# Adding a residual by TensorE's identity product instead of VectorE, ahead of the last norm

## The edit

TensorE multiplies the identity by `x_own[:, j, :]` into `proj_bank(j)`, between the two halves of the projection and in place of three warming matmuls. ScalarE copies each completed bank to `x_own[:, j, :]`, ahead of the instruction that has the Silu table loaded. VectorE waits for the copy and makes only the square sum. The wait for `own_biased` moves from VectorE to TensorE, and TensorE waits for both copies before it warms in a bank that one of them reads.

```diff
@@ norm_stats (VectorE)
                         if kind == "mlp":
-                            own_residual(j)
+                            dve.wait_ge(own_x, j + 1)
                         st(v.tensor_tensor_reduce(out=xn[z][:, j, :], in0=src, in1=src, scale=1.0 / D, scalar=RMS_EPS, op0=M, op1=AD,
                                                   accum_out=nrm[:, z, 1, j:j + 1]))
@@
-            def own_residual(j):
-
-                add_own(j, proj_bank(j), j + 1)
-                dve.wait_ge(own_x, j + 1)
@@
-            dve.wait_ge(own_biased, 1)
             norm("mlp", 0)
@@ scalar
                 a.activation(u_k[0][:, KD - 1, j * P:(j + 1) * P], last_part_bank(j), ACT.Copy).then_inc(u_ready, 1)
+            for j in range(OT):
+                act.wait_ge(own_out_ready, j + 1)
+                a.activation(x_own[:, j, :], proj_bank(j), ACT.Copy).then_inc(own_x, 1)
             a.activation(warm[:, :], zeros_bf[:, 0:1], ACT.Silu)
@@ tensor
                 nc.tensor.transpose(last_out_bank(j), pv_sb[:, j * P:(j + 1) * P], ident[:, :]).then_inc(out_last, 1)
-            keep_warm(WARM_TAIL[1], BU_BANK)
+            pe.wait_ge(own_biased, 1)
+            for j in range(OT):
+                mm(proj_bank(j), ident[:, :], x_own[:, j, :], start=False, stop=False, skip_group_check=True)
@@
             ins.then_inc(tr_ready, 1)
+            pe.wait_ge(own_x, OT)
             keep_warm(WARM_TAIL[4], FF_OUT)
```

## The computation

```python
# layer 0: y + gate_a * S5(ln(y) mod), then y + gate_ff * FF(ln(y) mod)      (2, 1024, 256), fp32
# layer 1, of which the end matters here:
x = x + gate_msa[:, None, :] * (attn_out @ proj_w + proj_b)
h = _rms(x) * (1.0 + scale_mlp[:, None, :]) + shift_mlp[:, None, :]      # x * rsqrt(mean(x*x) + 1e-6)
mlp = jax.nn.silu(h @ w1_w) * (h @ w3_w) @ w2_w
x = x + gate_mlp[:, None, :] * mlp
```

## Baseline

| | us |
|---|---|
| median of 3 runs | 207.71 (207.25 to 207.9) |
| the profiled execution: time / span of the slowest core | 207.67 / 205.9 |
| busy in the span: TensorE, VectorE, ScalarE, GpSimd | 191.4, 154.6, 117.3, 73.8 |
| spans of the 8 cores | 205.0 to 205.9 |

### One profiled run, no edit

How to read it: one execution, slowest core, us unless ns; L and a number is a source line. 1 busy time by engine, 2 the same in 40 slices (tenths; PEclk the granted TensorE clock), 3 DMA queues, 4 the chain that set the end, 5 groups by cost and what they waited for, 6 DMA issues and landing times.

```text
span 205.9 us, 3778 instructions; the slowest of 8 cores (205.0 to 205.9 us)
## 1 busy us (share of the span) xinstructions
PE 191.4 (93%) x1378; PEld 135.4 (66%) x1378; DVE 154.6 (75%) x368; ACT 117.3 (57%) x196; POOL 73.8 (36%) x112
## 2 busy tenths in 40 slices
PE   8997889799999999999997997979999999999994
PEld 2456678578999699699683744435455455544993
DVE  4989998856888568979897899999998959117121
ACT  6055964348618748734985676246585678863120
POOL 5128101568997757416825645006000000001000
DMA  4999995000000000064028046780000000000001
GB/s 84 279 310 301 319 296 188 23 0 0 2 5 0 0 3 0 0 120 87 0 47 158 5 86 118 166 255 3 1 3 0 0 3 1 3 0 2 3 0 51
DMA packets 19586, 15.04 MB, mean 73 GB/s; under 512 B 13488, under 2 KB 17008, under 8 KB 19568
## 3 DMA queue, kind: packets, MB, share of 16 engines
q1 hardware_dynamic: 19568, 14.80, 27.0%
HBM read 11.38 MB, written 0.26 MB: 57 GB/s over the span
## 4 chain that ended last, share of the span: by engine, by line
PE 47%; DVE 29%; issue 9%; POOL 6%; ACT 6%; DMA 1%; POOLq 0%; SPq 0%; DVEq 0%; ACTq 0%
DVE pmax L1258 7%; PE P L2029 6%; PE P L1721 5%; PE P L2016 5%; PE P L1974 4%; PE P L1803 3%; PE P L1816 3%; PE P L1788 3%; PE P L1775 3%; PE P L2159 2%; POOL nrm L606 2%; PE P L1711 2%; PE P L1833 2%; DVE s_buf L1171 2%; DVE bn L842 1%
## 5 line engine op out<-in xcount | busy, mean ns | idle before, releaser
L1258 DVE TENSOR_REDUCE pmax<-P 128x1 f32<-128x512 f32 x64 | 40.3, 681 | 3.4 <-PE P L1974 3.2
L1676 ACT ACTIVATE s_buf<-P 128x1024 f32<-128x1024 f32 x32 | 31.0, 1021 | 13.7 <-PE P L2016 13.7
L1721 PE MATMUL P<-zeros_bf 128*128 128x512 bf16 x97 | 27.3, 415 | 1.3 <-DVE zeros_bf L939 1.0
L1974 PE MATMUL P<-work,q_st 96*128 96x512 bf16 x64 | 20.5, 382 | 2.9 <-DVE pmax L1258 1.2
L1816 PE MATMUL P<-w_hi,h_hi 128*128 128x256 f32 x64 | 19.2, 299 | 0.0
L1487 ACT ACTIVATE s_buf<-P,small 128x256 f32<-128x256 f32 x32 | 13.4, 469 | 9.5 <-PE P L1788 5.2
L1721 PEld LDWEIGHTS P<-zeros_bf 128*128 128x128 bf16 x97 | 9.9, 106 | 13.1 <-issue 4.3
L1816 PE MATMUL P<-w_hi,h_lo 128*128 128x256 f32 x64 | 18.1, 283 | 0.0
L1816 PE MATMUL P<-w_lo,h_hi 128*128 128x256 f32 x64 | 18.1, 283 | 0.0
L2029 PE MATMUL P<-s_buf,v_all 128*32 128x256 f32 x256 | 17.1, 385 | 0.2 <-ACT s_buf L1676 0.2
L1495 ACT ACTIVATE h_hi<-s_buf 128x512 fp32r<-128x512 f32 x16 | 9.8, 628 | 12.5 <-PE P L1816 12.3
(11 more groups left out here) (257 smaller groups left out, 427.5 us busy)
## 6 DMA issues: line engine op xcount, KB each, us to landing
v_all<-in_L_cond_W SPq DMA_DIRECT2D x2, 1024.0 KB, 18.0
work<-in_L_cond_adaln_w SPq DMA_DIRECT2D x1, 1536.0 KB, 23.7
s_buf<-in_L_cond_w_w SPq DMA_DIRECT2D x2, 640.0 KB, 8.3
work<-in_L_cond_Wm SPq DMA_DIRECT2D x1, 768.0 KB, 10.3
w_qkv<-in_L_cond_qkv_w SPq DMA_DIRECT2D x1, 768.0 KB, 13.3
s_buf<-in_L_cond_w_w SPq DMA_DIRECT2D x1, 704.0 KB, 5.0
x_tok<-in_x SPq DMA_DIRECT2D x2, 256.0 KB, 5.1
work<-in_L_cond_Wm SPq DMA_DIRECT2D x1, 512.0 KB, 5.4
```

The costliest lines, as they stand in the source:

```text
L1258: v.tensor_reduce(out=pmax[:, m, hd, t, half:half + 1], in_=bank, axis=AX.X, op=ALU.max).then_inc(bank_used, 1)
L1676: a.activation(probs[:, b % PROBS, :], (P01, P23)[b % 2][:, :], ACT.Exp).then_inc(p_ready, 1)
L1721: mm(bank, zeros_bf[:, :], zeros_bf[:, :].unsqueeze(1).to_broadcast([P, BANK // P, P]), start=True, stop=True)
L1974: return mm(bank, q_st[0:SP_ROWS, h, t * P:(t + 1) * P], k_st[0:SP_ROWS, h, half * BANK:(half + 1) * BANK], start=True, stop=True)
```

## Expected

Every later instruction was taken to wait, through the second norm, for the stretch from the last attention product. Sum: -0.38 + 0.05 + 0.05 = -0.28 us against 207.71 us, forecast 207.4 us, no measurable change, range 206.9 to 207.9 us.

## On the chip

Run time stayed within half a per cent, down by 0.21%.

| | before | after |
|---|---|---|
| median of 16 runs, us | 207.77 | 207.31 |
| ratio | | 0.9979 (95%: 0.9971 to 0.9988) |
| profiled execution: time / span, us | 207.67 / 205.9 | 207.38 / 205.6 |
| VectorE / ScalarE busy, us | 154.6 / 117.3 | 153.8 / 118.0 |

The account below looks back on a forecast made before the run.

Parts of the forecast that it names:

- The copy takes the add's place one to one, so the first square sum starts no sooner: Before the second norm: ScalarE's copy (0.39 us) lasts about as long as VectorE's add (0.42 us); first square sum near 185.75.
- The second square sum starts 0.38 us sooner, held by ScalarE's second copy: Before the second norm: second copy overlaps first square sum, runs 185.72 to 186.11; second square sum near 186.16, not 186.54.
- the two charges of 0.05 us: Set against the 0.38 us saved before the second norm: 0.05 us for the identity products, 0.05 us for one more handover.
- The identity products are mostly hidden; 0.05 us charged: On TensorE before project: products (about 0.85 us) replace warming matmuls (about 0.64 us); transpose slips 0.2 us, mostly absorbed; 0.05 charged.
- One more handover between engines, 0.05 us: Before the second norm: the change adds one more handover between engines, charged at 0.05 us.
- ScalarE's table load has room behind the copies: On ScalarE: the 1.28 us load moves to about 186.1 to 187.4, still ahead of its next use at 188.94.
- The way to the other side that was named: On ScalarE: load placed ahead of the copies holds the first 0.8 us back, ending near 208.2 us; slower overall given 0.14.

## Afterwards

### Why the prediction was right, and where its sum was off

The main cause of the 0.44 us is that the second tile's evacuation (the copy of the finished bank to `x_own`) now runs on ScalarE while VectorE makes the first tile's square sum. Shown by taking away only that overlap: with the first square sum made to wait for both copies, the root (GpSimd's power -1/2 behind the square sums) began 0.44 us later than in the changed kernel, and the kernel took 207.58 us, ratio 1.0004 to the kernel before, as if nothing had been changed. With VectorE making the copies itself and TensorE still making the sums, the kernel took 207.66 us, ratio 1.0001.

The forecast was 207.4 us, called no measurable change by a bound of 0.3%, from a sum of -0.28 us. Measured were 207.31 us and -0.44 us (0.25 to 0.60). The change is under the bound, but it could be measured: the interval of the ratio, 0.9971 to 0.9988, leaves out 1. In the traces the gain is 0.38 us: the root begins 5.41 us after the start of the last attention product before, and 5.03 us after it now. Times such as 4.10 us below are counted from that start too, and those such as 184.53 from the start of the span (core 0 before, core 4 after). Point by point:

- *The copy takes the add's place one to one, so the first square sum starts no sooner.* Held but for 0.07 us: it starts at 4.17 us, against 4.10 before. ScalarE's copy took 0.38 us, VectorE's add 0.42 us. With the identity products left out it started at 4.10 us again, so the 0.07 us are theirs.
- *The second square sum starts 0.38 us sooner, held by ScalarE's second copy.* This is the term that was mis-sized. The distance from the first square sum to the second was forecast to shrink by 0.38 us, from 0.79 to 0.41; it shrank by 0.44 us, to 0.35. The second did not wait for its copy, since 0.35 us is also their distance where that copy had been done for 0.25 us or more (0.36 us with the first square sum waiting for both copies, 0.35 us with the table load ahead of them). What ends last there is VectorE itself. That the second square sum began almost where it was forecast, at 4.52 us against 4.51, is luck: the forecast of its place left out the two charges of 0.05 us that its sum then added, and with them it would have been 4.61 us.
- *The identity products are mostly hidden; 0.05 us charged.* Measured 0.07: with the products left out and the three warming matmuls back, the first copy started at 3.55 us in place of 3.62. The mechanism was half as argued. The transposes slipped by 0.18 us and `project` still started on time, as forecast, but its four records took 1.11 us in place of 1.03. All of that lies between the first record and the second, 0.30 us apart (184.53 and 184.83) where they had been 0.22 apart (184.56 and 184.78). The trace has one difference ahead of it: the first weight load of `project`, which had begun 0.19 us ahead of its matmul, now began 0.02 us ahead. The likely reading is that the matmul had time in hand and the weight load had not; it is not shown, as no run moved the weight load alone.
- *One more handover between engines, 0.05 us.* The handover cost more and came to nothing net. From the copy's end to the square sum's start passed 0.17 us, where add to square sum had taken 0.04, which is 0.13 us more. But the copy is 0.04 us shorter than the add, and ScalarE began to read the bank 0.09 us sooner than VectorE had (3.55 against 3.64, with the same TensorE work). That these cancel was not foreseen.
- *ScalarE's table load has room behind the copies.* Held: it ran 186.08 to 187.36 and ScalarE's next work on data was at 188.55. The way to the other side that was named, the load ahead of the copies, was real as a mechanism and not what happened: written in that order, the kernel took 207.96 us, ratio 1.0013, with the root 0.78 us later than in the changed kernel (0.8 had been named, with 208.2 us).

So the sum in the trace is -0.44 for the overlap, +0.07 for the products and 0 for the handover and what cancels it, which is -0.37 against the -0.38 read directly; the rest is rounding. Against the forecast's -0.28 the overlap gave 0.06 us more, the handover cost 0.05 less and the products 0.02 more. Between -0.38 and the timed -0.44 lies less than the interval's half width of 0.18 us, and nothing in the traces asks for another cause.

VectorE gained nothing from doing a copy in place of an add: its copy out of PSUM took 0.42 us, as did its add. The Trainium skill ("VectorE: DVE Perf Modes", section "Why PSUM operands drop a tier") says that an fp32 operand in PSUM keeps VectorE at its basic rate; by that rule, the two cost the same, and the trace agrees. So the identity product paid nothing by itself (ratio 1.0001). It is there so that a plain copy is left for ScalarE, which adds no two tensors anywhere in this kernel; ScalarE's copy without the product was not tried, as the residual would then be missing.

### What to carry to other kernels

When one engine does "evacuate tile 0, reduce tile 0, evacuate tile 1, reduce tile 1" in a chain, moving the evacuation to an idle engine can win the second evacuation, as it did here (0.44 us), but no more than down to where the reducing engine runs back to back (0.35 us here); find that floor from the distance of two such instructions with their inputs ready. If the idle engine can only copy, let TensorE make the sum in the bank beforehand, in a place where it only keeps itself warm; here that delayed the chain by 0.07 us, so check the weight load behind that place as well as the matmul. Before moving work to ScalarE, look for its table loads: on the wrong side of the copies the one load of 1.28 us turned a gain of 0.21% into a loss of 0.13%.

### What the runs showed of the hardware

- A VectorE instruction that stood waiting for ScalarE began 0.17 us after the copy's end (185.25 plus 0.38 is 185.63, then 185.80; 0.16 us when it waited for both copies), while a second one, queued behind a running instruction, began 0.08 us after its copy's end (186.07 to 186.15) and no later than VectorE's own spacing. Whether the cost of a handover is hidden for a busy engine in general was not tried.
- ScalarE started 0.09 us sooner than VectorE on the same fresh bank (3.55 against 3.64 us from the start of the last attention product). Its two copies stood 0.44 us apart when the second bank was being finished and 0.26 us apart when both were ready (0.64 less 0.38), so in the changed kernel the second copy is paced by TensorE.
- The table load cost its own 1.28 us and showed nothing behind it: the next ScalarE instruction began 0.02 us after its end (184.76 plus 1.28, then 186.06), and nothing ahead of it: behind the copies it began 0.01 us after their end (185.25 plus 0.82, then 186.08). The Trainium skill ("ScalarE: Activation LUTs", section "What ACT_TABLE_LOAD costs") gives about 1283 ns for the load, which this trace bears out, and a drain of about 1380 ns more for each switch. No such drain shows here, and the measurement decides.
